# Attention probabilities: low halves transposed by DMA, high halves as f16 on TensorE

### Which function is being tuned?

```python
mod = silu(c) @ W_mod + b_mod
sh_msa, sc_msa, g_msa, sh_mlp, sc_mlp, g_mlp = split(mod, 6)
x = x + g_msa * attention(layernorm(x) * (1 + sc_msa) + sh_msa, W_qkv, W_out, b_out)
x = x + g_mlp * ff(layernorm(x) * (1 + sc_mlp) + sh_mlp, W1, b1, W2, b2)   # erf gelu
# attention, per batch and head: softmax(q @ k.T / 8) @ v
```

### Which lines change?

- High halves: POOL now writes the divided probabilities directly as f16 (`probs_hi`, two buffers). PE transposes those f16 blocks, eight to a tile, into f16 PSUM, and ACT copies both heads of a tile with one instruction of 1024 elements.
- Low halves: DVE makes them before any transpose, as probs * recip - probs_hi, from SBUF, into `probs_lo`. SyncE then issues one DMA transpose of 128x512 f16 for each head and tile, eight to a pair, into `probsT_lo`. PE adds the products with the low halves (`values_lo`) in the pair after next.
- `probs_lo` lies in the memory of the gates. The gate rows are computed on four partitions, stored to DRAM, and replicated to 128 partitions by DMA after the last pair.
- The orders of PE, ACT, DVE and POOL within a pair are changed to suit, with new waits on `lo_made` and `lo_turned`.

```diff
+        ident_half = sb("ident_half", [P, P], F16)
...
-        silu_rep = r2_temp[:, 0:CC * B * P].rearrange("p (c b m) -> p c b m", c=CC, b=B)
-        bmod_rep = r2_temp[:, 2 * T:3 * T].rearrange("p (g d) -> p g d", g=2)
+        gate_rows = r2_temp[0:B, 0:T].rearrange("p (g d) -> p g d", g=2)
+        bmod_rows = r2_temp[0:B, 2 * T:3 * T].rearrange("p (g d) -> p g d", g=2)
         bias_raw = r2_temp[:, 3 * T:4 * T].rearrange("p (g d) -> p g d", g=2)
         bias_hi = r2_temp[:, 4 * T:5 * T].bitcast(F16)[:, 0:2 * D].rearrange("p (g d) -> p g d", g=2)
+        cond_sb = r2_temp[0:B, 5 * T:5 * T + COND]
         h_hi = r2[:, 0, 0, :].rearrange("p (f t) -> p f t", f=FC)
         h_lo = r2[:, 0, 1, :].rearrange("p (f t) -> p f t", f=FC)
         r3 = sb("r3", [P, QT, 2, T], F32)
         probs = r3
+        probs_hi = sb("probs_hi", [P, 2, 2, T], F16)
+        probs_lo = gates[:, :, :, :].rearrange("p b g d -> p (b g d)").bitcast(F16).rearrange(
+            "p (t h k) -> p t h k", t=QT, h=2)
...
+        ps_half = ps_turn[:, :, :].rearrange("p b t -> p (b t)").bitcast(F16).rearrange("p (b h k q) -> p b h k q", b=2, h=2, k=KC)
...
+            gate_store = nc.dram_tensor("gate_store", (B, 2 * D), F32).ap()
...
-            sp.wait_ge(gates_made, B)
-            sp.wait_ge(mod_made, 2)
-            for b in range(2, B):
-                sp.dma_start(x_of[b], x_tiles[:, b, :, :]).then_inc(x_loaded[b], 16)
-            sp.wait_ge(v_made, NP)
-            sp.dma_start(x_res, x_tiles).then_inc(xr_loaded, 16)
+            sp.wait_ge(gates_read, 1)
+            sp.dma_start(gate_store, gate_rows.rearrange("b g d -> b (g d)")).then_inc(gates_stored, 16)
+            def turn_lo(p, qt):
+                if qt == 0 and p >= 2:
+                    sp.wait_ge(vals_made, p - 1)
+                for h in range(2):
+                    sp.wait_ge(lo_made, 2 * (QT * p + qt) + h + 1)
+                    sp.dma_start_transpose(probsT_lo[:, p % 2, h, :, qt * P:(qt + 1) * P],
+                                           probs_lo[:, qt, h, :]).then_inc(lo_turned[qt][h], 16)
+            def replicate_gates(b):
+                for h in range(2):
+                    sp.wait_ge(lo_turned[b][h], 16 * NP)
+                sp.dma_start(gates[:, b, :, :].rearrange("p g d -> p (g d)"),
+                             gate_store[b:b + 1, :].to_broadcast([P, 2 * D])).then_inc(gates_loaded[min(b, 1)], 16)
+            for p in range(NP):
+                for qt in range(QT):
+                    turn_lo(p, qt)
+                    if p == NP - 1 and qt == 1:
+                        sp.wait_ge(v_made, NP)
+                        sp.dma_start(x_res[:, 0, :, :], x_tiles[:, 0, :, :]).then_inc(xr_loaded[0], 16)
+                if p == 0:
+                    sp.wait_ge(gates_stored, 16)
+                if p == 1:
+                    sp.wait_ge(mod_made, 2)
+                    for b in range(2, B):
+                        sp.dma_start(x_of[b], x_tiles[:, b, :, :]).then_inc(x_loaded[b], 16)
+            replicate_gates(0)
+            sp.dma_start(x_res[:, 1:B, :, :], x_tiles[:, 1:B, :, :]).then_inc(xr_loaded[1], 16)
+            for b in range(1, B):
+                replicate_gates(b)
...
+            pool.wait_ge(consts_ready, 1)
+            nc.gpsimd.tensor_copy(ident_half[:, :], ident[:, :]).then_inc(consts_ready, 1)
...
                 s = QT * p + qt
                 pool.wait_ge(recip_ready, s + 1)
-                nc.gpsimd.tensor_tensor(probs[:, qt, :, :], probs[:, qt, :, :],
+                if qt >= 2 or exists(p, back=1):
+                    pool.wait_ge(turned, s - 1)
+                    pool.wait_ge(lo_made, 2 * (s - 1))
+                nc.gpsimd.tensor_tensor(probs_hi[:, qt % 2, :, :], probs[:, qt, :, :],
                                         recip[:, qt, :].unsqueeze(2).to_broadcast([P, 2, T]),
                                         ALU.mult).then_inc(probs_scaled, 1)
...
                 if exists(j):
                     scale(j, 0)
                     scale(j, 1)
+                    scale(j, 2)
                 if exists(j, back=2):
                     split_outputs(j - 2, early)
                 if exists(j):
-                    scale(j, 2)
                     scale(j, 3)
                 if early and j in LN_PARTS:
                     modulated_lo(*LN_PARTS[j])
...
             def exps(p, u, qt):
                 act.wait_ge(max_ready, QT * p + qt + 1)
+                if exists(p, back=1):
+                    act.wait_ge(lo_made, 2 * (QT * (p - 1) + qt + 1))
                 for h in range(2):
                     e = nc.scalar.activation(probs[:, qt, h, :], ps_scores[qt % 2][:, h, :], ACT.Exp,
...
-            def turn_hi(p, u, qt, h):
-                act.wait_ge(turned, 2 * (QT * p + qt) + h + 1)
-                nc.scalar.activation(probsT_hi[:, u, h, :, qt * P:(qt + 1) * P],
-                                     ps_turn[:, h, :].rearrange("p (k q) -> p k q", k=KC),
+            def turn_hi(p, u, qt):
+                act.wait_ge(turned, QT * p + qt + 1)
+                nc.scalar.activation(probsT_hi[:, u, :, :, qt * P:(qt + 1) * P], ps_half[:, qt % 2, :, :, :],
                                      ACT.Copy).then_inc(turn_hi_ready, 1)
...
+                if u == 0 and exists(p, back=2):
+                    act.wait_ge(vals_first_made, p)
                 nc.scalar.activation(v_hi[:, 2 * u:2 * u + 2, :, :],
                                      ps_proj[:, :].rearrange("p (k w m) -> p k w m", k=2, w=2), ACT.Copy,
...
             def pair(j, u):
                 early = isinstance(j, int) and j < FIRST
+                if exists(j):
+                    exps(j, u, 0)
                 if exists(j, back=1):
-                    turn_hi(j - 1, 1 - u, 1, 0)
-                    turn_hi(j - 1, 1 - u, 1, 1)
-                    turn_hi(j - 1, 1 - u, 2, 0)
-                if exists(j):
-                    exps(j, u, 0)
+                    turn_hi(j - 1, 1 - u, 1)
                 if exists(j, ahead=1):
                     k_part(j + 1, 1 - u)
                 if exists(j, back=1):
-                    turn_hi(j - 1, 1 - u, 2, 1)
+                    turn_hi(j - 1, 1 - u, 2)
                 if exists(j):
                     exps(j, u, 1)
-                if exists(j, back=1):
-                    turn_hi(j - 1, 1 - u, 3, 0)
-                    turn_hi(j - 1, 1 - u, 3, 1)
                 if exists(j, back=2):
                     copy_outputs(j - 2)
+                if exists(j, back=1):
+                    turn_hi(j - 1, 1 - u, 3)
                 if early:
                     if j == 0:
                         act.wait_ge(wqkv_loaded[1], 16 * DC)
                     for h in WQKV_PARTS.get(j, ()):
                         wqkv_part(h, h + 1)
-                if exists(j):
-                    exps(j, u, 2)
                 if exists(j, ahead=1):
                     q_part(j + 1, 1 - u)
                 if early and j in LN_PARTS:
                     b, c = LN_PARTS[j]
                     modulate(b, c, ps_vals[:, :])
                 if exists(j):
-                    turn_hi(j, u, 0, 0)
+                    exps(j, u, 2)
+                    turn_hi(j, u, 0)
                     exps(j, u, 3)
-                    turn_hi(j, u, 0, 1)
                     v_part(j, u)
...
+            act.wait_ge(lo_made, 2 * QT * NP)
...
-            link(nc.vector.tensor_tensor(silu_c[:, :, :], exp_c[:, :, :],
-                                         ps_vals[:, 0:CC * B].rearrange("p (c b) -> p c b", c=CC), ALU.mult))
-            nc.vector.tensor_copy(silu_rep, silu_c[:, :, :].unsqueeze(3).to_broadcast([P, CC, B, P])).then_inc(silu_ready, 1)
+            nc.vector.tensor_tensor(silu_c[:, :, :], exp_c[:, :, :],
+                                         ps_vals[:, 0:CC * B].rearrange("p (c b) -> p c b", c=CC), ALU.mult).then_inc(silu_ready, 1)
...
-            def gate_rows(b):
-                dve.wait_ge(gates_made, b + 1)
-                nc.vector.tensor_tensor(gates[:, b, :, :], gate_bank(b).rearrange("p (g d) -> p g d", g=2),
-                                        bmod_rep, ALU.add).then_inc(gates_read, 1)
+            def gate_sums():
+                dve.wait_ge(small_loaded, 16 * 6)
+                dve.wait_ge(gates_made, 1)
+                nc.vector.tensor_tensor(gate_rows, ps_turn[0:B, 0, :].rearrange("p (g d) -> p g d", g=2), bmod_rows,
+                                        ALU.add).then_inc(gates_read, 1)
...
-            def turn_lo(p, u, qt, h):
-                dve.wait_ge(turn_hi_ready, 2 * (QT * p + qt) + h + 1)
-                nc.vector.tensor_tensor(probsT_lo[:, u, h, :, qt * P:(qt + 1) * P],
-                                        ps_turn[:, h, :].rearrange("p (k q) -> p k q", k=KC),
-                                        probsT_hi[:, u, h, :, qt * P:(qt + 1) * P],
-                                        ALU.subtract).then_inc(turn_lo_ready, 1)
+            def lo_part(p, qt):
```

(163 more changed lines are left out.)

### What did one profiled run look like?

The page is one execution under the profiler, slowest core; times in us unless marked ns, Lnnn a source line. Parts: engine busy times, 40 slices in busy tenths (PEclk is TensorE's granted clock), DMA queues, the critical chain, the costliest instruction groups (busy, mean ns, idle before and its releaser), DMA issues.

```text
span 646.8 us, 12771 instructions
## 1 busy us (share of the span) xinstructions
PE 602.4 (93%) x4450; PEld 367.5 (57%) x4450; DVE 486.5 (75%) x887; ACT 450.5 (70%) x1016; POOL 331.4 (51%) x231
## 2 busy tenths in 40 slices
PE   4997889898899999999999999999998989999986
PEld 3464445454455555555555555555555757686846
DVE  5488977999979778888888888888887356454642
ACT  3474788886788888887888887888877153525270
POOL 0233567876777887886566776567775200000000
PEclk9997999999999999999999999999999999999999
DMA  8810000000000000000000000000002100000001
GB/s 267 302 52 15 1 1 0 2 2 1 1 2 2 1 1 2 1 1 2 0 0 0 0 0 0 0 0 0 0 2 87 45 1 18 17 2 32 0 32 33
DMA packets 13781, 14.94 MB, mean 23 GB/s; under 512 B 2984, under 2 KB 12208, under 8 KB 13744
## 3 DMA queue, kind: packets, MB, share of 16 engines
q1 hardware_dynamic: 13744, 14.44, 6.8%
HBM read 12.34 MB, written 2.10 MB: 22 GB/s over the span
## 4 chain that ended last, share of the span: by engine, by line
PE 74%; DVE 13%; ACT 9%; issue 1%; POOL 1%; DMA 1%; SPq 0%; ACTq 0%
PE ps_turn L947 15%; PE ps_scores L931 11%; PE ps_vals L908 11%; PE ps_proj L840 6%; PE ps_proj L842 6%; PE ps_proj L841 6%; PE ps_scores L842 4%; PE ps_scores L840 4%; PE ps_scores L841 4%; DVE neg_max L661 3%; ACT r L430 3%; DVE r L672 3%; ACT r L437 2%; DVE r L637 1%; PE ps_vals L841 1%
## 5 line engine op out<-in xcount | busy, mean ns | idle before, releaser
L347 POOL TENSOR_TENSOR r<-r,recip 128x1024 f32<-128x1024 f32 x128 | 241.9, 1896 | 165.3 <-DVE recip L667 165.2
L672 DVE TENSOR_TENSOR r<-ps_turn,r 128x512 f16<-128x512 f32 x256 | 169.4, 682 | 46.9 <-ACT r L437 46.3
L430 ACT ACTIVATE r<-ps_scores,neg_max 128x512 f32<-128x512 f32 x256 | 175.6, 704 | 22.7 <-DVE neg_max L661 22.6
L437 ACT ACTIVATE r<-ps_turn 128x512 f16<-128x512 f32 x256 | 149.1, 603 | 52.7 <-PE ps_turn L947 51.2
L661 DVE TENSOR_REDUCE neg_max<-ps_scores 128x2 f32<-128x1024 f32 x128 | 155.5, 1216 | 15.5 <-PE ps_scores L931 15.3
L947 PE MATMUL ps_turn<-ident,r 128*128 128x128 f32 x1024 | 153.1, 280 | 8.3 <-DVE r L672 7.3
L947 PEld LDWEIGHTS ps_turn<-ident,r 128*128 128x128 f32 x1024 | 110.7, 141 | 73.8 <-issue 56.5
L931 PE MATMUL ps_scores<-r 64*128 64x512 f16 x768 | 100.8, 382 | 1.5 <-DVE r L637 1.5
L908 PE MATMUL ps_vals<-r,v_hi 128*64 128x512 f16 x512 | 78.3, 385 | 4.6 <-ACT r L406 4.6
L931 PEld LDWEIGHTS ps_scores<-r 64*128 64x128 f16 x768 | 29.9, 95 | 55.5 <-issue 33.0
L430 ACT ACTIVATION_READ_ACCUMULATOR r<-ps_scores,neg_max 128x1 f32 x256 | 56.7, 221 | 0.0
(11 more groups left out here) (126 smaller groups left out, 900.8 us busy)
## 6 DMA issues: line engine op xcount, KB each, us to landing
r<-in_L_cond_W_qkv_dram SPq DMA_DIRECT2D x2, 1152.0 KB, 10.3
r<-in_x_dram SPq DMA_DIRECT2D x4, 512.0 KB, 4.1
r<-in_L_cond_W_dram SPq DMA_DIRECT2D x2, 1024.0 KB, 13.9
wqkv<-in_x_dram SPq DMA_DIRECT2D x1, 2048.0 KB, 9.6
out_dram<-wqkv SPq DMA_DIRECT2D x8, 256.0 KB, 2.1
r<-in_L_cond_W_mod_dram SPq DMA_DIRECT2D x1, 1024.0 KB, 6.4
r<-in_L_cond_W_out_dram SPq DMA_DIRECT2D x1, 1024.0 KB, 13.8
r<-in_L_cond_W_qkv_dram SPq DMA_DIRECT2D x2, 384.0 KB, 5.3
```

Of the source, the lines that this page charges most:

```text
L347: nc.gpsimd.tensor_tensor(probs[:, qt, :, :], probs[:, qt, :, :], recip[:, qt, :].unsqueeze(2).to_broadcast([P, 2, T]), ALU.mult).then_inc ...
L430: e = nc.scalar.activation(probs[:, qt, h, :], ps_scores[qt % 2][:, h, :], ACT.Exp, bias=neg_max[:, qt % 2, h:h + 1], accum_out=sums[:, u, ...
L437: nc.scalar.activation(probsT_hi[:, u, h, :, qt * P:(qt + 1) * P], ps_turn[:, h, :].rearrange("p (k q) -> p k q", k=KC), ACT.Copy).then_in ...
L672: nc.vector.tensor_tensor(probsT_lo[:, u, h, :, qt * P:(qt + 1) * P], ps_turn[:, h, :].rearrange("p (k q) -> p k q", k=KC), probsT_hi[:, u ...
```

### How long did it take before?

| what | value |
|---|---|
| median of 3 runs | 648.86 us (648.28 to 649.63) |
| the profiled execution: its time, its span | 648.62 us, 646.8 us |
| busy PE, DVE, ACT, POOL | 602.4, 486.5, 450.5, 331.4 us (93, 75, 70, 51%) |
| TensorE clock granted over the span | 0.993 |
| last transposes of probabilities (`ps_turn<-ident,r`) start | 504.0 us |
| gate products (`silu_rep`), 128x256 f32, 379 ns each | 32 |
| a pair in mid-attention, from one output copy to the next | 381.43 to 395.16 us |

### Faster or slower?

The kernel now needs 21.1% more time.

| | before | after |
|---|---|---|
| median | 648.57 us (647.88 to 649.63) | 786.02 us (779.61 to 789.52) |
| ratio | | 1.2106, 95% interval 1.2016 to 1.2197 |
| span of the profiled execution | 646.8 us | 787.7 us |
| first and last output copy of a pair (ACT, `r<-ps_vals`) | 68.0, 512.7 us | 69.9, 653.5 us |
| a pair, mean of 31 | 14.35 us | 18.83 us |

The last two lines follow from the one above: (512.7 - 68.0) / 31 and (653.5 - 69.9) / 31. Of the 140.9 us by which the span grew, 31 x 4.48 = 138.9 lie in the pairs, 1.9 before the first output copy, and 0.1 behind the last.

A forecast was written before the change was run, and what follows sets the result against it. The prediction took PE to bound mid-attention, busy for all 13.70 us of a pair, and DVE to limit afterwards. Savings of 37 us in pairs and 3 at the start, less 5 at the end, gave about -35: 614 us, range 594 to 668.

The forecast's parts named there:

- the price of DVE: In attention, eight 682 ns subtractions become eight multiply-subtracts from SBUF at about 693 ns; DVE stays near 11.8 us a pair.
- the 12.5 forecast: In mid-attention, a pair takes 12.5 us, with DVE as the limit and some waits between three engines at 11.4 to 11.8.
- The rival in the prediction: In attention, eight DMA transposes at 2.1 us, one after another, need 16.8 us a pair, kernel 745 us; slower had 0.33.
- The f16 transposes: On PE in attention, 32 f16 transposes a pair at 0.055 us take 1.8 us, where the f32 ones took 4.1.
- PE as a whole: In a mid-attention pair, PE would need 13.7 - 4.1 + 1.8 = 11.4 us.
- ACT's wide copies: In attention, ACT swaps eight copies of 603 ns for four twice as long and stays near 11 us a pair.
- Over 31 pairs: In attention, a saving of 1.2 us a pair over 31 pairs, 37 us in all.
- The start: At the start of the kernel, fewer gate products save about 3 us.
- the end: At the end of attention, about 5 us are given back, as the last values and the gates wait for DMA.

### Why was the prediction wrong?

**The main cause.** The forecast was 614 us, with a range of 594 to 668; measured were 786.0 us, after 648.6. The kernel became slower because DVE and POOL now stop each other. The new DVE instruction that makes the low halves (probabilities times reciprocal, minus the high halves) has two inputs in SBUF and lasted 1555 ns in the mean (721 to 2440). The subtraction that it replaced read one of its inputs from PSUM, and none of the 256 lasted over 693 ns, though POOL divided in the same pairs:

```profile
L672 DVE TENSOR_TENSOR r<-ps_turn,r x256: 662/681/693, 35.4 to 505.1; 128x512 f16<-128x512 f32 x128
```

With POOL's division replaced by a fill that reads next to nothing from SBUF, the new instruction took 789 ns and the kernel 597.0 us. With DVE reading only one SBUF tensor, by an instruction that also writes its accumulator, and POOL's division left alone, DVE's instruction took 739 ns (median) and the kernel 607.3 us. And the kernel before, with nothing changed but this one operand taken from SBUF, took 765.0 us.

**The step that failed** was the price of DVE: the prediction said that eight multiply-subtracts out of SBUF "should cost about the 693 ns of the subtraction there", so that DVE stays near 11.8 us a pair. It had no term for POOL reading SBUF at the same time. The 693 ns came from a subtraction in the MLP stage, from 530 to 631 us, where POOL is idle (its busy tenths over the span, and the view of that line, before):

```profile
POOL 0233567876777887886566776567775200000000
```

```profile
L824 DVE TENSOR_TENSOR r<-r x32: 691/693/693, 530.4 to 630.9; 128x512 f16<-128x512 f32 x32
```

As the price of the instruction by itself it was nearly right, 743 ns in the median once POOL hardly read SBUF; the overlap was what failed. In attention POOL's division is released by the same reciprocal on DVE after which DVE goes on to its multiply-subtracts, so in the timeline the two start within 0.3 us of each other. Eight instructions at 1555 instead of 693 ns are 6.9 us more, which takes DVE from 11.8 to 18.7 us, and a pair took 18.8 us instead of the 12.5 forecast.

**Which instructions meet.** With POOL dividing the multiply-subtract took 1555 ns in the mean, with POOL filling 789; single ones of 2167 and 2375 ns ended 0.55 us after POOL; and a `tensor_scalar` with one SBUF input took 1258 ns (median, one execution) without accumulator output and 739 with it. The Trainium skill, on its page "SBUF — State Buffer", section "Who interferes with whom", states that a DVE instruction with two SBUF inputs contends with a GpSimd instruction that reads SBUF but not with one that only writes it. It calls the shared port pair an exclusive lock, and says that issue order decides who blocks. It also states that plain `tensor_scalar` in its two-port mode can contend, while the form that also writes out its accumulator does not. The runs agree with these three, as far as durations show it; none shows the ports themselves. The same section says that DMA never contends with a compute engine; with the transposes taken out the instruction still took 1531 ns.

**The rival in the prediction**, that eight DMA transposes one after another need 16.8 us a pair, gave 745 us. The outcome lies on its side, but not for its reason: without the transposes the kernel still took 780.5 us, and in the run at 597.0 us all eight fitted in a pair of 12.3 us. Each landed 2.4 to 2.5 us after its issue, so one after another they would have needed about 20 us; they overlapped, at about 0.6 us of the 16 DMA engines each.

**What held, and what did not.** These terms can be read in the run at 597.0 us, in which the two engines hardly meet. The f16 transposes took 2.00 us a pair (pieces of 1.00, 0.55 and 0.45 us) where 1.8 was forecast and the f32 ones took 4.1. PE as a whole was forecast at 11.4 us and was busy for 12.27: the rest of its pair took 10.3 us where the prediction carried over 9.6, among it the 24 products of the values, 3.06 us in four pieces where they had been 2.84 in two. ACT's wide copies took 1025 ns in place of two of 603. The pair of 12.3 us stands near the 12.5 expected, but with DVE at 12.07 and PE at 12.27 us it was not DVE alone that limited. Over 31 pairs the mean fell from 14.35 to 12.91 us, 45 us in all where 37 were forecast. The start gave 9.0 us (first output copy at 59.0 us after 68.0, with the first pairs in it), where 3 were set down without a sum, and the end, for which 5 us were set down, cost 0.1. So the direction was right for a kernel in which the two engines keep apart, and the 614 us would have been 7 to 17 us too high for the runs at 607.3 and 597.0; the smaller terms were each off by 5 to 8 us.

What stays open: no run had both the full computation and no meeting of the two. The 179 to 189 us between 786.0 us and these two runs are an estimate of what the cause is worth, and 597.0 and 607.3 us are not the time of a finished kernel.

### What carries over to other kernels?

When an operand moves from PSUM to SBUF on DVE, ask what POOL does at that moment. A duration taken from a stage in which POOL rests is not the price beside a POOL instruction that reads SBUF; look at the shortest and longest of the line, and not only at its mean, since a stand of this kind shows as a long busy instruction and not as idle time. If the two must overlap, keep one DVE input in PSUM, or let POOL only write, or find a form that reads one SBUF input, and then look at its durations beside POOL: of the two forms tried here, one kept at most 747 ns and the other reached 2126.

### What did the runs show of the hardware?

- In the two meetings read from the timelines one engine ran and the other stood, and the order of starting decided which: POOL's division took 1.89 us when first and 2.24 us when DVE was 0.23 us ahead. Over the whole kernel its mean went from 1896 to 2158 ns.
- A 128x512 f32 to f16 `tensor_scalar` took 454 ns at the shortest beside 719 ns with accumulator output, yet the kernel with the faster form took 709.5 us (one execution) and the one with the slower form 607.3 us.
- A DVE multiply-subtract with two SBUF inputs took 743 ns (median) in the kernel in which POOL fills, and 1640 ns in the one in which POOL divides.
- A DMA transpose of 128x512 f16 from SBUF to SBUF landed 2.4 us after its issue, and eight in 12.3 us kept the DMA engines only 42% busy.
